# A graph kernel: adjacency columns of 16 destinations summed in eight PSUM banks

**Profiler page.** How to read it: one execution, slowest core, us unless ns; L and a number is a source line. 1 busy time by engine, 2 the same in 40 slices (tenths; PEclk the granted TensorE clock), 3 DMA queues, 4 the chain that set the end, 5 groups by cost and what they waited for, 6 DMA issues and landing times.

```text
span 3591.4 us, 61211 instructions
## 1 busy us (share of the span) xinstructions
PE 2631.1 (73%) x21650; PEld 1800.7 (50%) x21650; DVE 2669.9 (74%) x6481; ACT 746.7 (21%) x1463; POOL 2147.8 (60%) x2362
## 2 busy tenths in 40 slices
PE   4567667888797577777777767798776776776777
PEld 2222223644563355655555555676555555555566
DVE  7999998444523478888878788766887887878787
ACT  2798997311331300000000000153000000000000
POOL 2999997000000377777777777413777777777771
PEclk8788998999898776566666665798656666666658
DMA  1000000000000211111111111112111111111111
GB/s 54 1 1 1 1 1 6 2 1 1 1 2 1 60 54 53 54 54 53 53 54 54 54 54 53 43 76 75 54 54 54 53 53 54 54 54 54 54 53 33
DMA packets 76111, 138.01 MB, mean 38 GB/s; under 512 B 29902, under 2 KB 44640, under 8 KB 75810
## 3 DMA queue, kind: packets, MB, share of 16 engines
q0 software_dynamic: 53120, 108.90, 11.0%
q1 hardware_dynamic: 18934, 24.46, 1.9%
q10 hardware_dynamic: 3756, 0.73, 0.1%
HBM read 116.35 MB, written 17.62 MB: 37 GB/s over the span
## 4 chain that ended last, share of the span: by engine, by line
PE 33%; DMA 26%; POOL 26%; issue 7%; DVE 6%; ACT 1%; ACTq 1%; DVEq 0%; POOLq 0%
DMA adj<-table,adj 26%; POOL lo_hot L646 13%; PE banks L525 13%; POOL adj L672 12%; PE banks L452 10%; PE banks L569 2%; PE banks L581 2%; PE banks L614 1%; PE banks L435 1%; DVE stats L1143 1%; PE banks L391 1%; PE banks L439 1%; PE banks L554 1%; PE banks L420 1%; DVE zT L1226 1%
## 5 line engine op out<-in xcount | busy, mean ns | idle before, releaser
L525 PE MATMUL banks<-adj 128*128 128x129 f16 x13280 | 1496.4, 286 | 606.9 <-DMA adj<-table,adj 575.9
L672 POOL DMA_INDIRECT adj<-table,adj x1660 | 1570.8, 946 | 539.1 <-PE banks L525 288.3
L525 PEld LDWEIGHTS banks<-adj 128*128 128x128 f16 x13280 | 1158.0, 130 | 949.8 <-DMA adj<-table,adj 928.8
L1337 DVE TENSOR_TENSOR adj<-adj,banks 128x516 f32 x1660 | 1146.7, 691 | 411.2 <-PE banks L525 360.0
L1321 DVE TENSOR_SCALAR adj<-adj 128x512 f16<-128x512 f16 x1660 | 682.4, 411 | 0.0
L646 POOL TENSOR_SCALAR lo_hot<-minus_iota,zT 128x128 f16<-128x128 f16 x652 | 497.4, 781 | 1.1 <-PE banks L408 0.6
L408 PE MATMUL banks<-hi_hot,lo_hot 128*128 128x400 f16 x1172 | 344.2, 379 | 166.7 <-POOL lo_hot L646 75.7
L452 PE MATMUL banks<-adj,split 128*128 128x512 f16 x1750 | 349.7, 364 | 70.1 <-DVE split L1169 70.1
L1069 DVE TENSOR_SCALAR hi_hot<-iota,zT 128x400 f16<-128x400 f16 x1172 | 357.2, 344 | 0.0
L653 POOL MEMSET adj<- 128x1548 f16 x1 | 1.4, 1387 | 524.0 <-PE banks L452 524.0
L408 PEld LDWEIGHTS banks<-hi_hot,lo_hot 128*128 128x128 f16 x1172 | 113.9, 100 | 396.7 <-DVE hi_hot L1069 157.7
(11 more groups left out here) (209 smaller groups left out, 1712.0 us busy)
## 6 DMA issues: line engine op xcount, KB each, us to landing
adj<-table,adj POOLq DMA_INDIRECT x1660, 2.5
table<-adj SPq DMA_DIRECT2D x25, 512.0 KB, 2.6
table<-split SPq DMA_DIRECT2D x6, 256.0 KB, 2.3
out_dram<-xres SPq DMA_DIRECT2D x6, 256.0 KB
adj<-in_L_gnn_W_dram SPq DMA_DIRECT2D x1, 1024.0 KB, 7.8
adj<-in_L_gnn_W_dram SPq DMA_DIRECT2D x2, 512.0 KB, 9.6
adj<-scr_index SPq DMA_DIRECT2D x1, 830.0 KB
scr_index<-adj SPq DMA_DIRECT2D x1, 512.0 KB
```

The lines of the kernel that those rows point to most:

```text
L525: m = e.matmul(ps[:, g * CH // 2:g * CH // 2 + b - a], hot[:, s, g * P:g * P + P], gath[:, s, a:b], start=(q == 0), stop=(q == 1), skip_gr ...
L672: e.indirect_dma_start(gath[:, s, 0:2 * D], None, table, bass.IndirectOffsetOnAxis(ap=index[:, which, j:j + 1].bitcast(U32), axis=0)).then ...
L1337: e.tensor_tensor(a, a, ps[:, :].rearrange("p (g d) -> p g d", g=G)[:, :, 0:D + 1], ALU.add).then_inc(accumulated, 1)
```

**Old kernel.**

| | before |
|---|---|
| median of 3 runs | 3593.03 us |
| the profiled execution | 3593.24 us |
| its span in the trace | 3591.4 us |
| VectorE busy in the span | 2669.9 us (74%) |
| TensorE busy | 2631.1 us (73%) |
| GpSimd busy | 2147.8 us (60%) |
| ScalarE busy | 746.7 us (21%) |
| granted TensorE clock, mean | 0.744 |

**Task.**

```python
x = layernorm(x + L0(x))   # 3 x: h = x @ W; segment_sum(w * h[col], row) + b; layernorm; relu
x = layernorm(x + L1(x))   # h = x @ W.T + b; segment_sum(h[src], dst)
x = layernorm(x + L2(x))   # (1 + eps) * x + segment_sum(x[src], dst); two matmul + batchnorm + relu
x = layernorm(x + L3(x))   # 8 relations, twice: per-relation mean of messages by dst, times W[r]
```

**Patch.** Windows have 16 destinations instead of 8, so that there are 977 steps instead of 1172 (782 tiles of edges, plus windows, minus 1). Each window is summed wholly in one of eight PSUM banks. The bank of each step comes from a packed word (8 fields of 3 bits in one 32-bit word) that TensorE loads into a register and takes apart with a division and a remainder by powers of eight. SyncE waits until a window's bank is free and raises a gate semaphore once per four steps. ScalarE clears each bank, and when the last step of the window is done copies the bank into adj, in place of the f16 stage and of VectorE's adds. lo_hot is written by GpSimd for 2 of 5 groups and by VectorE for 3 of 5; ScalarE writes none. The plan has four chunks instead of five, the adjacency's chunks come first, and the zeroing of adj is reduced to its last columns.

```diff
--- before.py
+++ after.py
...
-WA, WA_LOG2, GA = 8, 3, 2
+WA, WA_LOG2 = 16, 4
 WR, WR_LOG2 = 64, 6
 REGS = 32
-ACT_SHARE = (4, 9)
+POOL_SHARE = (2, 5)
+FIELDS = 8
...
-        pair = [ctx.enter_context(nc.psum_tensor(f"banks{i}", [P, 2 * CH], F32)) for i in range(4)]
-        bank = [pair[i // 2][:, i % 2 * CH:(i % 2 + 1) * CH] for i in range(8)]
+        banks = ctx.enter_context(nc.psum_tensor("banks", [P, 8, CH], F32))
+        bank = [banks[:, i, :] for i in range(8)]
+        pair = [banks[:, 2 * i:2 * i + 2, :].rearrange("p a b -> p (a b)") for i in range(4)]
...
+        LG = 4
+        NLO, NHI, NWIN = 8, 8, 8
+        AHEAD_LO, AHEAD_HI = 5, 6
+        NC = NB * WA
+        NG_LO = -(-JA // LG)
...
-        PICKS = [(1, a0, min(CH, JR - a0)) for a0 in range(0, JR, CH)]
-        NREL = len(PICKS)
-        PICKS += [(0, a0, min(CH, JA - a0)) for a0 in range(0, JA, CH)]
+        PICKS = [(0, a0, min(CH, JA - a0)) for a0 in range(0, JA, CH)]
+        NADJ = len(PICKS)
+        PICKS += [(1, a0, min(CH, JR - a0)) for a0 in range(0, JR, CH)]
+        NREL = len(PICKS) - NADJ
...
+        def by_pool(g):
+            return g * POOL_SHARE[0] % POOL_SHARE[1] < POOL_SHARE[0]
...
+            gate_regs = [e.alloc_register(f"gate{i}") for i in range(REGS)]
+            least = e.alloc_register("least_free")
+            e.wait_ge(gates_set, 1)
+            for g in range(NGATE):
+                if g % REGS == 0:
+                    n = min(REGS, NGATE - g)
+                    e.load(gate_regs[0:n], gate_row[:, g:g + n])
+                e.reg_alu(least, gate_regs[g % REGS], 1, ALU.max)
+                e.wait_ge(window_free, least)
+                e.sem_inc(gate, 1)
...
+            e.wait_ge(till_set, TB)
+            for b in range(TB):
+                rws = P if b < TFULL else TLAST
+                m = e.matmul(bank[0][0:1, 0:NWA], ones16[0:rws, :], till[0:rws, b, :], start=(b == 0), stop=(b == TB - 1))
+            m.then_inc(till_sum, 1)
+            e.wait_ge(ends_row, 1)
...
-            for g in range(NG_LO):
-                if by_act(g):
-                    e.wait_ge(low_act, turn_of[g] + 1)
-                else:
-                    e.wait_ge(low_pool, LG * (pool_of[g] + 1))
-                if g >= 4:
-                    e.wait_ge(staged, g - 3)
-                elif g == 0:
-                    e.wait_ge(planned, 1)
-                for m in range(LG):
-                    j, q = g * LG + m, m % GA
-                    e.wait_ge(high, j + 1)
-                    e.matmul(pair[g % 4][:, m // GA * CH:m // GA * CH + NC], lo_hot[:, g % NLO, m, :],
-                             hi_hot[:, j % NHI, :], start=(q == 0), stop=(q == GA - 1)).then_inc(crossed, 1)
+            words = [e.alloc_register(f"banks_of{i}") for i in range(REGS)]
+            e.wait_ge(words_set, 1)
+            for j in range(JA):
+                g, w = j // LG, j // FIELDS
+                if j % (FIELDS * REGS) == 0:
+                    n = min(REGS, NWORD - w)
+                    e.load(words[0:n], word_row[:, w:w + n])
+                if j % 4 == 0:
+                    e.wait_ge(gate, j // 4 + 1)
+                if j % LG == 0:
+                    e.wait_ge(low_pool if by_pool(g) else low_dve, low_at[g])
+                if j % 2 == 0:
+                    e.wait_ge(high, min(j + 2, JA))
+                word = e.snap(words[w % REGS], min_val=0, max_val=NWIN ** FIELDS - 1)
+                c = word // NWIN ** (j % FIELDS) % NWIN
+                e.matmul(banks[:, bass.ds(c, 1), 0:NC].rearrange("p o n -> p (o n)"), lo_hot[:, g % NLO, j % LG, :],
+                         hi_hot[:, j % NHI, :], start=False, stop=True, skip_group_check=True).then_inc(crossed, 1)
...
-            e.memset(flat[:, plan_end:free_end], 0.0).then_inc(rest_zero, 1)
-            e.wait_ge(planned, 1)
-            e.wait_ge(plan_out, 48 * NREL)
-            e.memset(flat[:, cut:plan_end], 0.0).then_inc(plan_zero, 1)
...
-            def distances(g, k):
-                i = turn_of[g]
-                if k == 0 and i >= 2:
-                    e.wait_ge(low_act, i - 1)
-                j = g * LG + k
-                e.activation(dist[:, i % 2, k * P:(k + 1) * P], iota[:, 0:P], ACT.Abs, bias=nlo[:, j:j + 1],
-                             scale=1.0).then_inc(low_dist, 1)
-
-            def low_hots(g):
-                if g >= NLO:
-                    e.wait_ge(crossed, (g - NLO + 1) * LG)
-                e.wait_ge(low_dist, LG * (turn_of[g] + 1))
-                e.activation(lo_hot[:, g % NLO, :, :].rearrange("p k i -> p (k i)"), dist[:, turn_of[g] % 2, :], ACT.Relu,
-                             bias=1.0, scale=-1.0).then_inc(low_act, 1)
-
-            e.wait_ge(planned, 1)
-            e.wait_ge(iotas_set, 1)
-            for g in act_groups[:2]:
-                for k in range(LG):
-                    distances(g, k)
-            for g in range(AHEAD_LO):
-                if by_act(g):
-                    low_hots(g)
-            due = [(act_groups[2], k) for k in range(LG)]
-            reach = 2
-            for g in range(NG_LO):
-                if g + AHEAD_LO < NG_LO and by_act(g + AHEAD_LO):
-                    low_hots(g + AHEAD_LO)
-                    if reach + 1 < len(act_groups):
-                        reach += 1
-                        due += [(act_groups[reach], k) for k in range(LG)]
-                for item in due[:2]:
-                    distances(*item)
-                due = due[2:]
-                e.wait_ge(crossed, LG * (g + 1))
-                if g >= NST:
-                    e.wait_ge(added, 2 * (g - NST) + 2)
-                e.activation(stage[:, g % NST, :, :], pair[g % 4][:, :].rearrange("p (h c) -> p h c", h=2)[:, :, 0:NC],
-                             ACT.Copy).then_inc(staged, 1)
+            for i in range(NWIN):
+                b = (i + 1) % NWIN
+                if b == 1:
+                    e.wait_ge(sums_read, len(PICKS) - 1)
+                if b == 4:
+                    e.wait_ge(sums_read, len(PICKS))
+                e.activation(bank[b][:, 0:NC], steps16[:, 0:NC], ACT.Copy, scale=0.0).then_inc(window_free, 1)
+            e.wait_ge(planned, NADJ)
+            e.wait_ge(plan_out, 48 * NREL)
+            e.wait_ge(ends_row, 1)
+            end_regs = [e.alloc_register(f"window_end{i}") for i in range(REGS)]
+            least = e.alloc_register("least_crossed")
+            for w in range(NWA):
+                k = w % REGS
+                if k == 0:
+                    n = min(REGS, NWA - w)
+                    e.load(end_regs[0:n], end_row[:, w:w + n])
+                e.reg_alu(least, end_regs[k], 1, ALU.max)
+                e.wait_ge(crossed, least)
+                v = bank[(w + 1) % NWIN][:, 0:NC]
+                e.activation(adj[:, :, w * WA:(w + 1) * WA], v.rearrange("p (h n) -> p h n", n=WA), ACT.Copy).then_inc(evicted, 1)
+                if w < NWA - NWIN:
+                    e.wait_ge(evicted, w + 1)
+                    e.activation(v, v, ACT.Copy, scale=0.0).then_inc(window_free, 1)
...
+            for b in range(TB):
+                e.tensor_scalar(till[:, b, :], steps16[:, 0:NWA], ends[:, 1, b:b + 1], None, ALU.is_ge).then_inc(till_set, 1)
+            e.memset(win_pad[:, :, :], 0.0).then_inc(own_dve, 1)
+            own.up()
+            e.wait_ge(till_sum, 1)
+            e.scalar_tensor_tensor(out=end_row, in0=bank[0][0:1, 0:NWA], scalar=1.0, in1=steps[0:1, 0:NWA],
+                                   op0=ALU.add, op1=ALU.add).then_inc(ends_row, 1)
...
+                        e.wait_ge(own_dve, own.n)
+                        e.tensor_copy(turn_i[32:33, :, :], win_pad[32:33, :, :]).then_inc(own_dve, 1)
+                        e.wait_ge(own_dve, own.up())
+                        e.tensor_scalar(turn_i[32:33, :, :], turn_i[32:33, :, :], NWIN - 1, None,
+                                        ALU.bitwise_and).then_inc(gates_set, 1)
+                        e.wait_ge(gates_set, 1)
+                        e.wait_ge(weight_set, FIELDS)
+                        e.tensor_tensor(win_pad[32:33, :, :], turn_i[32:33, :, :],
+                                        weight[32:33, :].unsqueeze(1).broadcast_to([1, NWORD, FIELDS]),
+                                        ALU.mult).then_inc(own_dve, 1)
+                        e.wait_ge(own_dve, own.up())
+                        e.tensor_reduce(word_f[32:33, :], win_pad[32:33, :, :], AX.X, ALU.add).then_inc(own_dve, 1)
+                        e.wait_ge(own_dve, own.up())
+                        e.tensor_copy(word_row, word_f[32:33, :]).then_inc(words_set, 1)
...
-            e.memset(flat[:, 0:cut], 0.0).then_inc(plan_zero, 1)
-            e.wait_ge(iotas_set, 1)
+            e.memset(adj[:, :, NWA * WA:NP], 0.0).then_inc(pad_zero, 1)
+            e.wait_ge(iotas_set, 2)
 
             def high_hot(j):
                 if j < JA:
@@ -1069,38 +1107,29 @@
```

(165 more changed lines are left out.)

1 line of the change is left out of this document (removed).

**Outcome.** Run time went down by 3.3%.

The kernel takes 3474.55 us (3471.60 to 3478.34), against 3591.95 us for the kernel before in the same comparison: ratio 0.9671, 95% interval 0.9656 to 0.9685, so about 117 us less. The prediction was 3448 us with a range of 3405 to 3530 us.

What follows compares the result with a forecast made beforehand. The adjacency stage, 500 of 3593 us, was taken as bound by GpSimd and VectorE at once; 129 us off its steps and about 16 us off start and tail make 145 us less: 3448 us, range 3405 to 3530 us.

Steps and rivals of the forecast that it cites:

- The old limit: Adjacency stage before the change: bound by GpSimd at 0.43 us per step and VectorE at 0.40 us; 1172 steps give 500 us.
- VectorE's new pace: Adjacency stage after the change: VectorE, without adds and with 3 of 5 lo_hot, takes 0.36 us per step.
- TensorE's queue, the way to be slower: Adjacency stage: register work over 0.55 us per step makes it 567 us, kernel about 3644 us; chance of slower 0.09.
- the steps of the stage: Adjacency stage: 977 steps at 0.38 us are 371 us, against 500 us before, 129 us less.
- an allowance of 0.02 us: Adjacency stage, per step: TensorE's register operations or contention with GpSimd may show, so 0.38 us was taken over VectorE's 0.36.
- The start and the tail: Around the adjacency stage: earlier start plus shorter tail, about 16 us less together.
- a plan chunk that goes: Start, before the adjacency steps: one plan chunk of five is dropped, about 10 us less.
- GpSimd's zeroing: Start, on GpSimd ahead of the first lo_hot: the 7.4 us zeroing goes.
- The price of the words: Start: new words, ends and gates together cost some 4 us, taken off the start's gain.

**Why the prediction was right, and where its terms were off.**

**The cause.** The adjacency stage was bound by what VectorE, GpSimd and ScalarE spend on a step. The change ended VectorE's adds, since PSUM now sums a whole window, and took the two-pass lo_hot from ScalarE and a part of lo_hot from GpSimd. The build, from the first matmul of the steps to the first of the turn, fell from 503.1 to 389.3 us. With an equally large add put back on VectorE every two steps, and everything else new, the kernel took 3583.3 us against 3474.6 us: 109 of the 117 us are gone. With the adds and their register loads merely left out of the old kernel it took 3540.3 us, only 53 us less than 3593 us, because ScalarE was then full (2.1 us idle in 220 us). So taking the adds away is necessary and not sufficient: what is left must come from easing the two other engines and from 977 steps in place of 1172. How that part divides was not tried by itself.

**The old limit: right, one engine short.** The prediction named GpSimd (0.43 us per step) and VectorE (0.40 us). ScalarE stood just behind: with the adds left out of the old kernel it was full, and the steps came every 0.38 us (446.5 us for 1172). The change relieved it too, so the omission cost nothing. The 780 ns per instruction on which GpSimd's 0.43 us rests were not GpSimd's own price: without the adds beside it the same instruction took 650 ns.

**VectorE's new pace: right.** One hi_hot and 0.6 of a lo_hot were to take 0.26 + 0.6 x 0.16 = 0.36 us per step. Measured, the steps took 385 us from the first matmul to the last, VectorE was idle for 24.4 us of them, and (385 - 24.4) / 977 = 0.37 us. The 0.16 us for a 128-column lo_hot came with no price of a column, so some luck is in it; it is what the trace shows when VectorE writes every lo_hot and GpSimd none (four in 0.72 us, 0.163 us from start to start). The 0.26 us of hi_hot was its pace beside a busy GpSimd; with GpSimd writing no lo_hot it was 0.23 us.

**TensorE's queue, the way to be slower: did not occur.** The prediction would have had the kernel slower if the registers ahead of a matmul took over 0.55 us per step. Word, division, remainder and address are one register instruction of 0.10 to 0.17 us per step, which overlaps the weight load. When TensorE has work waiting, four weight loads start within 0.7 us. In the timeline of TensorE after the stall at 206 us:

```profile
206.32 0.80 PEld L442 LDWEIGHTS banks<-hi_hot,lo_hot 128*128 128x128 f16 x4 [7.80 <-issue]
```

That is about 0.23 us per step. The matmuls behind these loads started 0.33 us apart, at a granted clock of 0.50 (1.2 GHz); both are below VectorE's 0.37 us, and far from 0.55 us.

**The step that was mis-sized: the steps of the stage, 129 us less forecast, 112 us measured.** The forecast was 371 us in place of 500, at 0.38 us per step; from the first matmul to the last it was 384.9 us in place of 496.5. The missing term is the register load. The prediction gave VectorE's 0.36 us an allowance of 0.02 us, 20 us in all, for register arithmetic and contention, and priced no load; measured over VectorE's 0.36 us are 9 us of slower pace and 24 us of idle time. A load of 32 registers holds TensorE's queue for 7.5 us, twice inside the stage, and a third one of 27 registers for 6.4 us. The ring of hi_hot holds eight steps, so VectorE stops, for 5.9, 6.4 and 4.3 us, 16.6 us of its 24.4. (Another 6.2 us are four short stops where TensorE waited for a late lo_hot of GpSimd, the last 1.6 us stand at the start.) The first of the three loads in the kernel after shows as one gap on TensorE and one on VectorE:

```profile
206.32 2.18 PE L442 MATMUL banks<-hi_hot,lo_hot 128*128 128x400 f16 x6 [7.45 <-issue]
206.87 1.32 DVE L1107 TENSOR_SCALAR hi_hot<-iota,zT 128x400 f16<-128x400 f16 x4 [5.94 <-PE banks L442]
```

With the same words loaded eight at a time the kernel took 3459.0 us, 16 us less, and the steps 367.5 us, which is below the 371 us forecast.

**The start and the tail, 16 us less forecast, 7.5 us measured.** The forecast was 10 us for a plan chunk that goes and 7.4 us for GpSimd's zeroing, less 4 us for new words, ends and gates, and about 2.6 us from the tail. The tail, from the last step to the turn, fell from 6.5 to 4.4 us, and the start came 5.4 us earlier. The price of the words was about right: they take five VectorE instructions, 4.1 us. But the plan ended at 92.0 us instead of 95.5 us, 3.4 us earlier and not 6, and from there to the first matmul it was still 9.0 us against 11.0 us, although the zeroing was gone. Two things filled its place. The relation's plan chunks now come last, and their writes must land, at 95.3 us, before VectorE may clear the last columns and write its first one-hots. And SyncE loads its 32 gate registers only when those writes have been issued, for 7 us, as the chain of waits of the kernel after shows:

```profile
93.26 0.33 SPq L351
93.59 0.06 issue
93.64 7.02 SPq L358
```

With four registers at a time in SyncE the first matmul came 2.3 us sooner after that point, so the load hid most of its 7 us behind VectorE's first one-hots. That the rest of the loss lies in the order of the plan follows from the timeline; no run with another order was made.

**What to carry to other kernels.**

Before an engine is relieved, price the next two in the same stage: here the old limit, the second and the third lay at 0.43, 0.40 and 0.38 us per step, and taking the adds alone gave 53 of 117 us. A register load is work in the queue of its engine; cut it so that one piece is shorter than what the rings between the engines hold, since eight registers at a time gave back 16 us that 32 at a time had cost. Sharing elementwise f16 work between VectorE and GpSimd paid far less here than the counts say: when VectorE took over all 392 lo_hot of GpSimd, 64 us of work, the kernel grew by 14 us only. Measure the whole, not the instruction.

**What the runs showed of the hardware.**

**Register loads are slow and differ by engine.** For 32 registers from SBUF: 7.5 us on TensorE, 6.5 us on SyncE, 6.8 us on ScalarE, and 2.1 us on VectorE (in the kernel before). On the first three the time goes with the count: 27 registers took 6.4 us and 8 took 1.9 us on TensorE, 4 took 0.88 us on SyncE and 0.91 us on ScalarE. That is 0.24 us per register on TensorE and 0.20 to 0.21 us on SyncE and ScalarE for 32. On VectorE it is 0.07 us per register for 32, and 0.11 us for 10, which took 1.07 us. The Trainium skill (Runtime: NRT & Kernel Launch, Instruction fetch mechanics) gives about 200 ns per register for register loads, for loads from HBM; the rows of SyncE and ScalarE agree with it, TensorE's are somewhat longer, and VectorE's are not near it.

**VectorE and GpSimd trade time in two regimes.** In two stretches of the kernel after, both engines are busy throughout. From 190 to 198 us:

```profile
191.67 0.84 DVE L1115 TENSOR_SCALAR lo_hot<-minus_iota,zT 128x128 f16<-128x128 f16 x4
192.43 2.41 DVE L1107 TENSOR_SCALAR hi_hot<-iota,zT 128x400 f16<-128x400 f16 x8
```

From 468 to 476 us:

```profile
469.66 1.94 DVE L1107 TENSOR_SCALAR hi_hot<-iota,zT 128x400 f16<-128x400 f16 x8
...
474.25 0.79 DVE L1115 TENSOR_SCALAR lo_hot<-minus_iota,zT 128x128 f16<-128x128 f16 x4
```

And GpSimd's instructions (ns, least, median, most), first from 190 to 199 us, then from 467 to 476 us:

```profile
L679 POOL TENSOR_SCALAR lo_hot<-minus_iota,zT x15: 598/621/727, 189.8 to 198.5; 128x128 f16<-128x128 f16 x15
```

```profile
L679 POOL TENSOR_SCALAR lo_hot<-minus_iota,zT x5: 999/1666/2598, 466.8 to 474.5; 128x128 f16<-128x128 f16 x5
```

Eight hi_hot take 2.41 us while GpSimd needs 0.62 us for a lo_hot, or 1.94 us while GpSimd needs up to 2.6 us. From start to start that is 0.30 us per hi_hot in the first stretch and 0.23 us in the second, which is also VectorE's pace when GpSimd writes no lo_hot at all. So in the first stretch VectorE pays and GpSimd keeps near its shortest time of 0.60 us, and in the second GpSimd pays. The Trainium skill (SBUF — State Buffer, Who interferes with whom) says that VectorE in its two-port modes and GpSimd lock a shared pair of ports against each other, and that the order of issue decides who blocks; the rows agree that now one and now the other pays, but no run here shows the ports or the order of issue as the reason. What switches from one regime to the other was not found.

**TensorE's granted clock was lower where it had less to do.** The profile shows it at 1.00 or 0.50 of full speed (2.4 or 1.2 GHz). From 200 to 420 us the mean was 0.90 in the kernel after, where a step took 0.39 us, and 0.58 with the adds put back, where a step took 0.50 us. The lower clock cost little there: with the adds put back VectorE waited for TensorE for 12.9 us in all, less than the 24.4 us of the kernel after. One register load of the kernel after shows the same at close range: from 180 to 198 us TensorE was busy for 12.5 of 18 us at 1.00, then it stood for 7.5 us, and from 206.3 to 210 us it worked without a pause at 0.50.
